# Segment sums of a message-passing block: attribute products in 64 columns, the carry as one product of the stage buffer, shifts made by group

## The edit

The three attribute products of a tile become two: attributes 0 and 1 share one product whose weights are 64 columns wide (strips 2 and 3), attribute 2 has one of 32 columns. The carry is no longer four products into the next group's bank before its sum: in the fold of group n one product of all 128 rows of the stage buffer of group n-1 with a 128x128 shift matrix adds it. Since strip 3 of `total` now holds another attribute, the fold has one more product. The shift matrices, which one VectorE operation of 128x1696 made for all groups ahead of the loop, are made one a group inside it (128x128, four buffers) from a constant `block_diff` that GpSimd prepares.

```diff
-        shift = r_rad.cut(NG * SPAN).rearrange("p (n m) -> p n m", n=NG)
+        shift = r_rad.cut(SHIFT_BUFS * P).rearrange("p (b m) -> p b m", b=SHIFT_BUFS)
...
-            g.memset(total[:, :], 0.0).then_inc(S["carry_zeroed"], 1)
+            g.memset(stage[:, STAGES - 1, :], 0.0).then_inc(S["carry_zeroed"], 1)
...
+            spans_of = block_diff[:, :].rearrange("p (b m) -> p b m", b=P // SPAN)
+            then(g.tensor_copy(spans_of, lane_diff[:, :].unsqueeze(1).to_broadcast((P, P // SPAN, SPAN))))
+            then(g.affine_select(out=spans_of, in_=spans_of, compare_op=ALU.is_ge, fill=-float(KEY_STEP), base=0,
+                                 pattern=[[-SPAN, P // SPAN], [0, SPAN]], channel_multiplier=1))
+            then(g.affine_select(out=spans_of, in_=spans_of, compare_op=ALU.is_ge, fill=-float(KEY_STEP), base=SPAN - 1,
+                                 pattern=[[SPAN, P // SPAN], [0, SPAN]], channel_multiplier=-1))
...
-                v.tensor_tensor(shift, lane_diff[:, :].unsqueeze(1).to_broadcast((P, NG, SPAN)),
-                                step_b[:, :].unsqueeze(2).to_broadcast((P, NG, SPAN)), ALU.is_equal).then_inc(step, 1)
...
+            def carry_shift(n):
+                if n >= SHIFT_BUFS:
+                    dve.wait_ge(L["combined"], n - SHIFT_BUFS + 1)
+                v.tensor_scalar(shift[:, n % SHIFT_BUFS, :], block_diff[:, :], step_b[:, n:n + 1], None, ALU.is_equal
+                                ).then_inc(L["shift_made"], 1)
...
                     messages(i, rows_in)
                     n = i // GP
+                    if i % GP == 0 and n < LG:
+                        carry_shift(n)
...
-            def carry(n):
-
-                if n:
-                    pe.wait_ge(L["copied"], n)
-                for k, part in enumerate((2, 3, 0, 1)):
-                    mm(bank[4 + n % 2][part * SPAN:(part + 1) * SPAN, k * C:(k + 1) * C], shift[:, n, :],
-                       total[:, k * C:(k + 1) * C], start=False, stop=True, skip_group_check=True)
-
             def add_up(i):
...
                 for j in range(2):
                     mm(bank[b][j * SPAN:(j + 1) * SPAN, :], hot[:, n % 2, t + j, 0, :], rows[s][:, j, 0:4 * C],
                        start=first, stop=True, skip_group_check=True)
-                if i == GP * n + 1:
-                    carry(n)
-                for k in range(3):
-                    for j in range(2):
-                        last = mm(bank[b][(2 + j) * SPAN:(3 + j) * SPAN, k * C:(k + 1) * C], hot[:, n % 2, t + j, 1 + k, :],
-                                  rows[s][:, j, 4 * C:5 * C], start=first and k == 0, stop=True, skip_group_check=True)
+                attr = rows[s][:, :, 4 * C:5 * C]
+                for j in range(2):
+                    mm(bank[b][2 * SPAN:4 * SPAN, 0:C], hot[:, n % 2, t + j, 1:3, :].rearrange("p k m -> p (k m)"), attr[:, j, :],
+                       start=first and j == 0, stop=True, skip_group_check=True)
+                for j in range(2):
+                    last = mm(bank[b][(2 + j) * SPAN:(3 + j) * SPAN, 2 * C:3 * C], hot[:, n % 2, t + j, 3, :], attr[:, j, :],
+                              start=False, stop=True, skip_group_check=True)
                 last.then_inc(L["summed"], 1)
 
             def combine(n):
 
                 pe.wait_ge(L["copied"], n + 1)
-                for k in range(4):
-                    last = mm(bank[4 + n % 2][k * SPAN:(k + 1) * SPAN, 0:C], stack[:, :], total[:, k * C:(k + 1) * C],
-                              start=True, stop=True, skip_group_check=True)
-                last.then_inc(L["combined"], 1)
+                pe.wait_ge(L["shift_made"], n + 1)
+                if n:
+                    pe.wait_ge(L["sums_taken"], n)
+                folded = bank[4 + n % 2]
+                for k, rows_ in enumerate((3 * SPAN, P, P, P)):
+                    mm(folded[k * SPAN:(k + 1) * SPAN, 0:C], stack[0:rows_, :], total[0:rows_, k * C:(k + 1) * C],
+                       start=True, stop=True, skip_group_check=True)
+                mm(folded[SPAN:2 * SPAN, 0:C], stack[3 * SPAN:P, :], total[3 * SPAN:P, 0:C], start=False, stop=True,
+                   skip_group_check=True)
+                mm(folded[:, 0:C], shift[:, n % SHIFT_BUFS, :], stage[:, (n - 1) % STAGES, :], start=False, stop=True,
+                   skip_group_check=True).then_inc(L["combined"], 1)
```

More of the change, by code:

```diff
@@ L29 @@
 STAGES = 4
+SHIFT_BUFS = 4
+SHIFT_AT = 20100
 KEY_STEP = 4096
@@ L75, in build @@
     EXTRA = -(-N // SPAN)
-    TABLE_STEPS = 10
+    TABLE_STEPS = 9
     FIRST_SPLITS = 2
@@ L174, in build @@
         lane_diff = sb("lane_diff", [P, SPAN], F16)
+        block_diff = sb("block_diff", [P, P])
         rounds = sb("rounds", [1, 1], I32)
@@ L241, in build @@
         hot = r_rad.cut(2 * WIDE * 4 * SPAN).rearrange("p (b t k m) -> p b t k m", b=2, t=WIDE, k=4)
-        shift = r_rad.cut(NG * SPAN).rearrange("p (n m) -> p n m", n=NG)
         stacks = r_rad.cut(STACK_BUFS * QUAD * P, BF16).rearrange("p (b t e) -> p b t e", b=STACK_BUFS, t=QUAD)
+        assert r_rad.at <= SHIFT_AT
+        r_rad.cut(SHIFT_AT - r_rad.at)
+        shift = r_rad.cut(SHIFT_BUFS * P).rearrange("p (b m) -> p b m", b=SHIFT_BUFS)
         LOOP_AT = max(STARTS, NW * D)
@@ L279, in build @@
         sums_in = [sem(f"sums_in{b}") for b in range(2)]
-        loop_names = """products_made basis_made src_hot_made key_off_made key_hot_made hot_made counted summed
+        loop_names = """products_made basis_made src_hot_made key_off_made key_hot_made hot_made shift_made counted summed
         copied combined sums_taken counts_taken table_step stored start_in angle_made turn_near turn_made sin_made wave_made
@@ L397, in _ @@
             at_reg = sp.alloc_register("first_node")
-            sp.wait_ge(S["tables_made"], 5)
+            sp.wait_ge(S["tables_made"], 4)
             sp.wait_ge(S["sums_zeroed"], 16)
@@ L442, in _ @@
                     sp.sem_inc(S["pass_seen"], 1)
-                    sp.wait_ge(S["carry_zeroed"], r + 2)
-                    sp.sem_inc(S["pass_seen"], 1)
                     sp.wait_ge(L["stored"], 64 * LG)
@@ L459, in _ @@
                     sp.wait_ge(L["copied"], LG)
+                    sp.wait_ge(L["shift_made"], LG)
                     sp.wait_ge(L["combined"], LG)
@@ L464, in _ @@
                     into = nodes_of(0)
-                    sp.dma_start(total[0:SPAN, :], into.rearrange("n k c -> n (k c)")).then_inc(L["start_in"], 16)
-                    sp.wait_ge(L["start_in"], 16)
+                    for k in range(4):
+                        sp.dma_start(stage[k * SPAN:(k + 1) * SPAN, STAGES - 1, :], into[:, k, :]).then_inc(L["start_in"], 16)
+                    sp.wait_ge(L["start_in"], 64)
                     for name in loop_names:
@@ L705, in _ @@
             act.wait_ge(S["bias_made"], 2)
-            act.wait_ge(S["tables_made"], 5)
+            act.wait_ge(S["tables_made"], 4)
             def key_offsets(i):
@@ L874, in _ @@
                     act.wait_ge(L["combined"], LG)
-                    a.copy(total[:, :], zeros_bf[:, 0:1].to_broadcast((P, 4 * C))).then_inc(S["carry_zeroed"], 1)
                     next_pass(act, r)
@@ L1042, in edge_tables @@
                                        in1=rel_c[:, 0:NG * GROUP], op0=ALU.mult, op1=ALU.subtract).then_inc(step, 1)
-                v.tensor_tensor(shift, lane_diff[:, :].unsqueeze(1).to_broadcast((P, NG, SPAN)),
-                                step_b[:, :].unsqueeze(2).to_broadcast((P, NG, SPAN)), ALU.is_equal).then_inc(step, 1)
-                dve.wait_ge(step, n + 5)
+                dve.wait_ge(step, n + 4)
             table_vec(9)
```

## The program it belongs to

```python
x_j = x[src]
v_j = x_j[:, :384].reshape(E, 128, 3)
s_j = silu(x_j[:, 384:] @ W1 + b1) @ W3 + b3
edge_basis = rbf * cutoff @ W2 + b2                  # of edge_weight, 20 waves
s1, s2, s3 = split(s_j * edge_basis)                 # 128 each
v_msg = v_j * s1[:, :, None] + s3[:, :, None] * edge_attr[:, None, :]   # 3 attributes
x = x + segment_sum(concat([v_msg.reshape(E, 384), s2]), dst)           # node sums
# ... a second block (U, V, gates) on x[src], a second segment sum, a layernorm
```

## The kernel as it stood

| | |
|---|---|
| time, median of 3 | 542.33 us (541.65 to 545.37) |
| profiled execution | 545.45 us, its span 543.6 us |
| mean granted TensorE clock | 0.954 of full speed |
| busy, share of the span | PE 460.5 us (85%), VectorE 453.7 us (83%), ScalarE 442.3 us (81%), GpSimd 365.9 us (67%), weight loads 290.4 us (53%) |
| first gather issued, last one issued | at 46.36 us, at 458.98 us |

### One profiled run, no edit

One profiled execution on the slowest core, in us unless ns is written; L12 is line 12 of the kernel. 1 busy time (PEld: TensorE's weight loads), 2 busy tenths in 40 slices (PEclk: granted clock), 3 DMA queues, 4 the chain that ended last, 5 costly groups with the idle time before them and its releaser, 6 DMA issues.

```text
span 543.6 us, 14464 instructions
## 1 busy us (share of the span) xinstructions
PE 460.5 (85%) x5180; PEld 290.4 (53%) x5181; DVE 453.7 (83%) x767; ACT 442.3 (81%) x836; POOL 365.9 (67%) x395
## 2 busy tenths in 40 slices
PE   4852879888988998988979997899898899679995
PEld 3311445445654655654645564565564566358783
DVE  4686999889999999999999998999998989431192
ACT  2452897878999999899899899799999999776442
POOL 8844777777777777777777777777777777350100
PEclk9855799989999999999999999999999999979999
DMA  8935888888888888888888888888888888310022
GB/s 235 333 152 159 251 255 259 253 282 251 267 265 284 254 266 277 254 256 252 254 242 282 265 251 275 259 267 266 253 247 263 283 257 252 104 41 1 2 98 97
DMA packets 46625, 123.17 MB, mean 227 GB/s; under 512 B 9379, under 2 KB 22249, under 8 KB 46545
## 3 DMA queue, kind: packets, MB, share of 16 engines
q0 software_dynamic: 25120, 102.91, 61.2%
q1 hardware_dynamic: 16993, 13.13, 7.7%
q10 hardware_dynamic: 4432, 6.10, 3.5%
HBM read 110.11 MB, written 12.00 MB: 225 GB/s over the span
## 4 chain that ended last, share of the span: by engine, by line
PE 27%; POOL 20%; DVE 17%; issue 14%; DMA 12%; ACT 8%; ACTq 1%; DVEq 1%; SPq 0%; POOLq 0%
POOL side L590 14%; PE psum L1510 8%; DMA side<-node_table,src_c 7%; POOL work L590 6%; DVE side L1087 5%; PE psum L1402 4%; PE psum L1364 3%; DMA xw<-in_x 3%; PE psum L1376 3%; PE psum L1396 3%; ACT side L714 2%; DVE side L1084 2%; DMA work<-node_table,src_c 2%; ACT scratch L723 2%; PE psum L1422 2%
## 5 line engine op out<-in xcount | busy, mean ns | idle before, releaser
L590 POOL DMA_INDIRECT side<-node_table,src_c x234 | 238.4, 1019 | 71.3 <-issue 65.8
L714 ACT ACTIVATE side<-key_no,less_key 128x320 bf16<-128x320 f32 x314 | 160.6, 567 | 0.3
L723 ACT ACTIVATE scratch<-side,one_f 128x640 bf16<-128x640 bf16 x157 | 129.5, 825 | 0.0
L1396 PE MATMUL psum<-side,scratch 128*32 128x512 f32 x468 | 124.0, 609 | 2.0 <-DVE side L1087 2.0
L1087 DVE TENSOR_TENSOR side<-side,psum 128x768 f32<-128x768 f32 x117 | 111.0, 949 | 0.0
L590 POOL DMA_INDIRECT work<-node_table,src_c x80 | 84.2, 1052 | 36.0 <-issue 33.6
L1364 PE MATMUL psum<-w2s,scratch 128*128 128x384 bf16 x314 | 79.8, 337 | 31.7 <-DVE side L1087 24.1
L1402 PE MATMUL psum<-side,scratch 128*32 128x128 f32 x1404 | 99.1, 277 | 0.0
L1084 DVE TENSOR_TENSOR side<-side,psum 128x512 f32<-128x512 f32 x117 | 80.0, 684 | 15.6 <-DMA side<-node_table,src_c 14.8
L1402 PEld LDWEIGHTS psum<-side,scratch 128*32 128x32 f32 x1404 | 71.7, 110 | 0.2
L669 ACT CAST scratch<-psum 128x512 bf16<-128x512 f32 x79 | 45.9, 581 | 25.8 <-PE psum L1357 25.1
(11 more groups left out here) (227 smaller groups left out, 793.8 us busy)
## 6 DMA issues: line engine op xcount, KB each, us to landing
side<-node_table,src_c POOLq DMA_INDIRECT x234
sum_rows<-stage SPq DMA_DIRECT2D x208, 16.0 KB
sum_rows<-zeros_bf SPq DMA_DIRECT2D x1, 2688.0 KB, 20.9
node_table<-work ACTq DMA_DIRECT2D x8, 320.0 KB, 3.6
scratch<-sum_rows SPq DMA_DIRECT2D x10, 256.0 KB
out<-xw SPq DMA_DIRECT2D x9, 256.0 KB
xw<-in_x ACTq DMA_DIRECT2D x1, 1728.0 KB
work<-node_table,src_c POOLq DMA_INDIRECT x80
```

The source lines that it names most:

```text
L590: g.indirect_dma_start(out=rows[i % SLOT_PAIRS][:, j, :], out_offset=None, in_=node_table, in_offset=bass.IndirectOffsetOnAxis(ap=src_c[:, ...
L714: a.activation(key_off[:, b, j, :], key_no[:, :], ACT.Abs, bias=less_key[:, t:t + 1]).then_inc(L["key_off_made"], 1)
L723: a.activation(key_hot[:, n % 2, t:t + 2, :], key_off[:, b, :, :], ACT.Relu, bias=one_f[:, :], scale=-1.0).then_inc(L["key_hot_made"], 1)
L1396: mm(bank[b][j * SPAN:(j + 1) * SPAN, :], hot[:, n % 2, t + j, 0, :], rows[s][:, j, 0:4 * C], start=first, stop=True, skip_group_check=True)
```

## Forecast, written ahead of the run

GpSimd's issue of the gathers was taken to pace the loop, leaving at most 7.9 us to win: 542.3 - 4 (slots freed sooner) + 1 (VectorE) + 1 (slowed gathers) - 0.3 (behind last gather) = about 540 us, range 535.5 to 544.

## On the chip

Slower: a run takes 20.2% more time than it did.

| | before | after |
|---|---|---|
| time, median of 10 | 542.33 us (540.47 to 549.15) | 653.2 us (650.26 to 654.27) |
| ratio | | 1.202, 95% interval 1.199 to 1.206 |
| profiled execution, its span | 545.45 us, 543.6 us | 651.66 us, 649.8 us |
| PE busy | 460.5 us (85%), 5180 records | 618.1 us (95%), 4344 records |
| mean granted TensorE clock | 0.954 | 0.961 |

The account below looks back on a forecast made before the run.

Parts of the forecast that it names:

- TensorE sheds two attribute products a pair: Loop of pairs: with four carry products fewer for two more in the fold, 0.5 to 0.7 us less a group.
- Carry and fold get cheaper: In each group, four carry products go for two more in the fold; part of the 0.5 to 0.7 us saved.
- GpSimd's issue of the gathers sets the pace, so the loop can win at most 7.9 us, and half of it is won: Loop of pairs: all but 7.9 us of 107.3 us idle before gathers is issue; slots freed sooner win about 4 us.
- The new VectorE operation costs 0.15 to 0.2 us: The 128x128 operation a group on VectorE, about 95% busy: 52 times, some 9 us in all.
- its idle time took it up as said: Most of VectorE's added 9 us falls in its waits for gathers; perhaps 1 us does not.
- The strongest way to the other side: VectorE becomes the pace with the added 9 us and the new operation meets every gather: 547 us.
- the 1 us for gathers slowed by the new operation: In the loop, short SBUF-to-SBUF operations stretch the issue of gathers they meet, costing some 1 us in all.
- the 0.3 us won behind the last gather: After the last gather, the shorter sums give perhaps 0.3 us.
- that the gathers' start does not wait for the 1.92 us table: In the setup the 1.92 us shift table goes, but the gathers' start does not wait for it.

## Review

### Why the prediction was wrong

It said 540 us, 535.5 to 544, within 1% of the time before the likeliest. The change took the kernel from 542.3 to 653.2 us.

**The main cause.** In these traces a product of 64 columns does not start until the products of 32 columns ahead of it are through, nor the other way round. The kernel before had hidden its six small attribute products of a pair in the two strips of the array that the two 512-wide products left free: the whole sum took 0.98 us. After, the four 64-column records wait for the 512-wide products (0.84 us without a weight load, where the next weights had come 0.01 us behind), take 0.58 us alone, and two 32-column products follow for 0.34 us: 1.91 us. With the 64-column product split back into two of 32 columns, and nothing else undone, the kernel took 544.3 us, 1.0007 of the time before (interval 0.9968 to 1.0047); with the 64-column products alone put into the kernel before, its carry and fold left as they were (so that it sums into other columns, with the same work), it took 633.1 us. The Trainium skill says on "TensorEngine Tiling (Array Packing)", Tiling Modes, Key Properties, that changing the tiling mode, not just the tile, drains TensorE, and that different tiles can load and multiply in parallel. These traces agree with both: the first 64-column load behind the 512-wide products comes after 0.82 to 0.84 us without a load, while a 32-column load for other strips starts 0.01 us behind the one before it.

**"TensorE sheds two attribute products a pair": the step that failed.** It counted products, and took a product less for time less: 0.5 to 0.7 us less a group of three pairs, with carry and fold, and from it 4 us less for the kernel. The pair's sum grew by 0.93 us instead, 2.8 us a group. The trace of before had the evidence: the products of the sum started within 0.02 us of each other, so the small ones had no time of their own to save. Nothing in the reckoning asked what ran beside them.

**"Carry and fold get cheaper": wrong as well, and small.** Four carry products of 32 columns, which overlapped, became one of 32 rows and 32 columns and one of 128 columns, the weights of each loaded after 0.20 us without a load. Sum, carry and fold in the pair that has the fold took 1.42 us before and 1.86 us with the new fold and attribute products of 32 columns. In a kernel that TensorE paces, carry, fold and shift together are worth 653.2 - 633.1 = 20.1 us; with 64-column products in both, such a pair took 2.78 instead of 2.35 us, which 52 groups make 22 us. While GpSimd sets the pace they cost nothing measurable.

**"GpSimd's issue of the gathers sets the pace, so the loop can win at most 7.9 us, and half of it is won": the pace was right for the kernel before, the 4 us were not there.** The profile puts an idle stretch down to what ended it last, and the 26 stretches put down to TensorE were no longer than the others:
```profile
POOL side L590 <- issue: 65.8, 216, 0.3
POOL side L590 <- PE psum L1402: 5.5, 18, 0.3
```
(Total us, times, the longest.) 7.9 / 26 = 0.30 us is what issue takes ahead of any gather. With the product split back the stretches put down to TensorE fell from 26 to 14 and from 7.9 to 4.3 us, and those put down to issue rose from 288 to 300. Without the stretch ahead of the first gather (12.0 and 13.2 us), GpSimd idled 95.3 us ahead of gathers before and 95.4 us then, and the time did not move beyond its interval. So fewer waits for a slot won nothing. And a ceiling on the gain says nothing of the loss. From 200 to 440 us TensorE was busy 216.5 us of 240, that is 90 pairs with 0.26 us idle each. So some 0.3 us more a pair was, by my estimate from these figures, all that it could take before it set the pace, and it got 0.93 us and the fold. The pair went from 2.67 to 3.38 us; 157 times the difference is 112 us, and 110.9 us were measured.

**"The new VectorE operation costs 0.15 to 0.2 us": it took 0.29 us** (24 of them 7.0 us from 200 to 440 us), 15 us in all. With the product split back, VectorE was busy 236.6 of these 240 us instead of 228.4, and its waits for gathers fell from 19.0 to 9.5 us, so its idle time took it up as said. The strongest way to the other side was sought here, on VectorE, with 547 us. It should have been TensorE. Two small terms did not show either: the 1 us for gathers slowed by the new operation (all gathers together kept GpSimd busy 319.9 us with the product split back, 322.6 us before), and the 0.3 us won behind the last gather (81.2 us from its start to the end instead of 80.2 us). **Setup:** that the gathers' start does not wait for the 1.92 us table was right as far as the runs show: the first gather began at 46.4 us before and at 45.2 us with the 64-column products alone, both with the table, and at 45.5 and 48.4 us without it, in the changed kernel and with the product split back.

### What to carry to other kernels

Before products are merged or widened, read in the timeline whether they run beside others: if their starts lie some 0.01 us apart, they are hidden, and their count is not their cost. In a stream of narrow products keep one weight width, or put those of each width together: the same products in the order 32, 32, 64 columns instead of 32, 64, 32 made the kernel 48 us faster. One width for all is not enough by itself: with every product of the sum 64 columns wide the kernel took 648.5 us, as the 512-wide products of the two tiles then shared strips and followed each other. When an engine is not the pace, work out its idle time per step (here 0.26 us) beside the most that can be won, for that is what a mistake may cost before it shows.

### What the runs showed of the hardware

- Where the column count of the weights changed, the next load came only when the products in flight were nearly through. The time without a load was 0.84 us from 32 to 64 columns and 0.81 us from 64 to 128, both behind 512-wide products, and 0.17 us from 64 to 32 behind 128-wide ones. A change of rows alone showed the same: 0.20 us ahead of the fold's product of 32 rows and 32 columns, behind ones of 128 rows and 32 columns.
- At equal width products for other strips overlapped, at 32 columns (16 records in 0.98 us, of which four are 512 wide) and, in the kernel with every product of the sum 64 columns wide, at 64 (12 records in 1.86 us, four of them 512 wide, about what those take by themselves). Four 64-column records by themselves, 128 wide, to the same strips, took 0.58 us.
- The Trainium skill says on "TensorE: Matmul & The Clock Gate", Part 3, The mechanism, that a weight load overlaps with matmuls in flight only when the row group differs. Here weights of 128 rows for strips 2 and 3 were loaded at 303.22 us while products of 128 rows in strips 0 and 1 ran from 303.21 to 303.83 us in the kernel before. The row groups are the same, only the columns differ, and the measurement decides.
